# A quarter of the LayerNorm column statistics as ScalarE row sums, and output added and stored per two channel groups

## The diff under test

ScalarE takes every fourth image column of the statistics: two activations of 128 values, a Copy and a Square, each with a running sum (`accum_out`) into `act_sums`, after every second group. VectorE keeps three columns of four, and adds one small reduction that puts ScalarE's sums in place. The output tile holds two groups: VectorE adds x to the two groups of a PSUM bank in one instruction, and one DMA stores them, where each group had its own add and store. The work of the boundary is moved into the last four groups of the image before it: channel sums with the second of them, the averaging product and the variance with the third, the deviation and its inverse with the fourth; the parts of all four groups are taken with the first.

```diff
-        ob = sb("out_sb", [P, 2, JG, W])
+        ob = sb("out_sb", [P, 2, 2 * JG, W])
...
+            for u in range(4):
+                lead(G - 4 + u, u, NI > 1, u if NI > 1 else None)
...
-                for u in range(CH):
-                    k = c * CH + u
+                for u in range(CH // 2):
+                    k = c * (CH // 2) + u
                     sp.wait_ge(s_ob, k + 1)
-                    sp.dma_start(out_v[bass.ds(k * JG, JG)].rearrange("a p w -> p a w"),
-                                 ob[:, u % 2]).then_inc(s_st[u % 2], 16)
+                    sp.dma_start(out_v[bass.ds(k * (2 * JG), 2 * JG)].rearrange("a p w -> p a w"),
+                                 ob[:, u]).then_inc(s_st[u], 16)
...
+            def column_sums(n, k, done):
+
+                wait(act, s_asum, done)
+                c, col = k % SPAN // 2, k % SPAN * 2 + 1
+                src = (ring[:, bass.ds((n % 2) * PAIRS + (k // SPAN) * (SPAN * JG), SPAN * JG), bass.ds(col, 1)]
+                       .rearrange("p j w -> p (j w)"))
+                for q, (f, scale) in enumerate(((ACT.Copy, 1.0 / PART), (ACT.Square, PART ** -0.5))):
+                    act.activation(unused[:, q], src, f, scale=scale,
+                                   accum_out=act_sums[:, q:q + 1, bass.ds(c, 1), bass.ds(k // SPAN, 1)]
+                                   .rearrange("p a b c -> p (a b c)")).then_inc(s_asum, 1)
...
+                if last == 3:
+                    deviation(state["n"] + 1)
...
+                if stats_too and (u % 2 and last is None or last == 0):
+                    act.wait_ge(s_part, (k + G - u) * 3 // 2 + 1)
+                    for m in ((1, 3) if last == 0 else (0,)):
+                        column_sums(state["n"] + 1, (k + m) % G, k + m + G - 1)
...
-                for w in range(2):
+                for w in columns:
                     col = k % SPAN * 2 + w
                     dve.bn_stats(...)
...
+            def columns(u, n=1):
+
+                return [w for w in range(2 * n) if (2 * u + w) % 4 != 3]
...
+                dve.tensor_reduce(sums[:].rearrange("p s (c r) -> p s c r", r=4)[:, :, :, 3:4].rearrange("p s c r -> p s (c r)"),
+                                  act_sums[:], AX.X, ALU.add).then_inc(s_sum, 1)
...
-                g, on = gated(k, 10)
-                if on:
-                    dve.wait_ge(s_omm, g + 1)
-                    wait(dve, s_st[s], 8 * (g - s))
-                    dve.tensor_tensor(ob[:, s], o_ps[:, 0:JG * W].rearrange("p (j w) -> p j w", j=JG),
-                                      ring[:, slot(g), :], ALU.add).then_inc(s_ob, 1)
+                g, on = gated(k, 11)
+                if on and s:
+                    q = 1 - u // 2
+                    dve.wait_ge(s_omm, g + 2)
+                    wait(dve, s_st[q], 4 * (g - 2 * q))
+                    dve.tensor_tensor(ob[:, q], o_ps.rearrange("p (j w) -> p j w", j=2 * JG),
+                                      ring[:, slot(g, 2), :], ALU.add).then_inc(s_ob, 1)
+                if last == 1:
+                    channel_sums(state["n"] + 1)
+                elif last == 2:
+                    variance(state["n"] + 1, state["n"])
+                elif last == 3:
+                    inverse(state["n"] + 1)
...
+                        if last == 3 and step == rows_down:
+                            pe.wait_ge(s_momr, 4 * (state["n"] + 1) + 1)
+                            pe.sem_inc(s_pass, 1)
                         step(g, par)
+                if last == 2:
+                    pe.wait_ge(s_wl, k - 8)
+                    pe.sem_inc(s_pass, 1)
+                    moments(state["n"] + 1)
```

More of the change, by code:

```diff
@@ L86, in conv_phase @@
         parts = sb("parts", [P, NCH, W, 6])
+        ACOLS = W // 4
+        act_sums = sb("act_sums", [P, 2, ACOLS, NCH])
+        unused = sb("unused", [P, 2, SPAN * JG], F16)
         means2 = sb("means2", [P, NCH, W, 2])
@@ L118, in conv_phase @@
         s_part, s_sum = sem("parts_ready"), sem("sums_ready")
+        s_asum = sem("act_sums_ready")
         s_mom, s_momr, s_var, s_std, s_stat = (sem("moments_mm"), sem("moments_read"), sem("var_ready"),
@@ L130, in conv_phase, with over_groups @@
         FIRST = 12
-        LAG = 10
-        def over_groups(eng, lead, boundary):
+        LAG = 12
+        def over_groups(eng, lead, boundary, first_moments=lambda: None):
+            first_moments()
             boundary(0)
@@ L137, in over_groups @@
                 lead(k, k % 4, NI > 1)
-            with eng.Fori(FIRST // 4, G // 4) as i:
+            with eng.Fori(FIRST // 4, G // 4 - 1) as i:
                 for u in range(4):
                     lead(i * 4 + u, u, NI > 1)
+            for u in range(4):
+                lead(G - 4 + u, u, NI > 1, u if NI > 1 else None)
             if NI > 2:
@@ L143, in over_groups @@
                     boundary(n)
-                    with eng.Fori(0, G // 4) as i:
+                    with eng.Fori(0, G // 4 - 1) as i:
                         for u in range(4):
                             lead(n * G + i * 4 + u, u, True)
+                    for u in range(4):
+                        lead(n * G + (G - 4 + u), u, True, u)
             if NI > 1:
@@ L181, in load @@
                 if reused:
-                    sp.wait_ge(s_ob, m * CH - 2 * G + CH)
+                    sp.wait_ge(s_ob, (m * CH - 2 * G + CH) // 2)
                     sp.sem_inc(s_pass, 1)
@@ L209, in _ @@
                     load(m, m % 2, False)
-            sp.wait_ge(s_zero, 5)
+            sp.wait_ge(s_zero, 6)
             for c in range(LOADS, max(pieces, default=0)):
@@ L226, in _ @@
             for s in range(2):
-                sp.wait_ge(s_st[s], 16 * (NG // 2))
+                sp.wait_ge(s_st[s], 16 * (NG // 4))
             if scratch:
@@ L235, in _ @@
             pool.memset(zeros[:], 0.0).then_inc(s_zero, 1)
+            pool.memset(parts[:], 0.0).then_inc(s_zero, 1)
             def boundary(n):
@@ L240, in boundary, with lead @@
                 state["n"] = n
-            def lead(k, u, stats_too):
+            def lead(k, u, stats_too, last=None):
                 s, o = u % 2, 1 - u % 2
@@ L287, in _ @@
                 act.dma_start(stage[:, at[k]:at[k] + shapes[k]], t).then_inc(s_const, 16)
-            act.wait_ge(s_zero, 5)
+            act.wait_ge(s_zero, 6)
             for r in (0, 32):
@@ L291, in _, with deviation, first_moments, boundary @@
                 act.dma_start(b_col[r:r + CG, :], bias_cols).then_inc(s_bias, 16)
-            def boundary(n):
+            def column_sums(n, k, done):
[7 more added lines that the diff above has]
+                                   .rearrange("p a b c -> p (a b c)")).then_inc(s_asum, 1)
+            def deviation(n):
                 act.wait_ge(s_var, n + 1)
                 act.activation(std[:], mom[:, 1, :], ACT.Sqrt).then_inc(s_std, 1)
-            def lead(k, u, stats_too):
+            def first_moments():
+                deviation(0)
+            def boundary(n):
+                state["n"] = n
+            def lead(k, u, stats_too, last=None):
                 s, o = u % 2, 1 - u % 2
@@ L332, in lead @@
                         act.activation(XD[0][:, 1 - u // 2], xn[:, 1 - u // 2], ACT.Copy).then_inc(s_xh, 1)
-            over_groups(act, lead, boundary)
+                if stats_too and (u % 2 and last is None or last == 0):
+                    act.wait_ge(s_part, (k + G - u) * 3 // 2 + 1)
+                    for m in ((1, 3) if last == 0 else (0,)):
+                        column_sums(state["n"] + 1, (k + m) % G, k + m + G - 1)
+            state = {}
+            for k in range(1, G, 2):
+                if k % SPAN == 1:
+                    x_loaded(act, k // SPAN * SPAN + (SPAN - 1))
+                column_sums(0, k, k - 1)
+            over_groups(act, lead, boundary, first_moments)
         @block.vector
@@ L339, in _ @@
             dve.memset(limit, CLAMP).then_inc(s_zero, 1)
-            dve.wait_ge(s_zero, 5)
+            dve.wait_ge(s_zero, 6)
             scale = {"up_rows": 2.0, "up_cols": -2.0 * 2.0 ** 0.5, "down_main_neg": -1.0, "down_tail_cols": -1.0}
@@ L361, in _, with part @@
                 n += 3
-            def part(n, k, u):
+            def part(n, k, u, columns):
                 if u == 0:
                     x_loaded(dve, n * G + k // SPAN * SPAN + (SPAN - 1))
-                for w in range(2):
+                for w in columns:
                     col = k % SPAN * 2 + w
@@ L371, in part, with channel_sums @@
                                  .rearrange("p j w -> p (j w)")).then_inc(s_part, 1)
-            def boundary(n):
-                dve.wait_ge(s_part, (n + 1) * (NCH * W))
+            def columns(u, n=1):
+                return [w for w in range(2 * n) if (2 * u + w) % 4 != 3]
+            def channel_sums(n):
+                dve.wait_ge(s_part, (n + 1) * (NCH * (W - ACOLS)))
+                dve.sem_inc(s_pass, 1)
```

(73 more changed lines are left out.)

## The computation

```python
def _ln_c(v, eps=1e-6):                       # over the channels of each pixel
    m = jnp.mean(v, axis=1, keepdims=True)
    s = jnp.var(v, axis=1, keepdims=True)
    return (v - m) / jnp.sqrt(s + eps)

def _L0_conv_ref(x, bias, up_filter, down_filter):
    y = _upfirdn2d_sep(x, up_filter, UP, 1, PADDING, float(UP * UP))   # 64x64 -> 138x138
    y = y + bias[None, :, None, None]
    y = jnp.where(y >= 0, y, y * SLOPE) * GAIN
    y = jnp.clip(y, -CLAMP, CLAMP)
    return _upfirdn2d_sep(y, down_filter, 1, DOWN, (0, 0, 0, 0), 1.0)  # back to 64x64

x = x + _L0_conv_ref(_ln_c(x), L0_conv_bias, L0_conv_up_filter, L0_conv_down_filter)
t = _to_tokens(x)
t = t + _L0_ffn_ref(_ln_t(t), gate_w, gate_b, w1, w3, w2)   # mixture of 64 experts, 8 per token
x = _from_tokens(t, x)
```

## The kernel as it stood

| | before |
|---|---|
| median of 3 runs | 5868.17 us (5865.28 to 5868.62) |
| the profiled execution | 5858.13 us, span 5856.5 us |
| TensorE matmul busy | 5218.7 us (89%) |
| VectorE busy | 4162.7 us (71%) |
| ScalarE busy | 3799.1 us (65%) |
| GpSimd busy | 3868.8 us (66%) |

### One profiled run, no edit

The page is one execution under the profiler, slowest core; times in us unless marked ns, Lnnn a source line. Parts: engine busy times, 40 slices in busy tenths (PEclk is TensorE's granted clock), DMA queues, the critical chain, the costliest instruction groups (busy, mean ns, idle before and its releaser), DMA issues. The chain is left out here.

```text
span 5856.5 us, 175584 instructions
## 1 busy us (share of the span) xinstructions
PE 5218.7 (89%) x61952; PEld 3689.0 (63%) x61953; DVE 4162.7 (71%) x8464; ACT 3799.1 (65%) x6112; POOL 3868.8 (66%) x2980
## 2 busy tenths in 40 slices
PE   4999999999999999998666667999999999999974
PEld 3878788787878888887555553444444444444444
DVE  7999999999999999997999982333333333333321
ACT  4878788787878878886998983444444444444421
POOL 4989899898989989896000005666666666676631
PEclk9999999999999999998888888999999999999986
DMA  7333333333333332223333329999999999999978
GB/s 170 105 101 105 98 109 104 101 105 97 110 93 113 104 99 86 79 80 110 135 136 118 130 98 213 222 209 220 212 217 215 214 218 212 221 209 222 211 164 322
DMA packets 1130405, 891.45 MB, mean 152 GB/s; under 512 B 848946, under 2 KB 915634, under 8 KB 1130292
## 3 DMA queue, kind: packets, MB, share of 16 engines
q1 hardware_dynamic: 1006368, 574.90, 35.4%
q0 software_dynamic: 122304, 314.64, 24.2%
q10 hardware_dynamic: 1620, 0.64, 0.1%
HBM read 382.47 MB, written 440.40 MB: 141 GB/s over the span
## 5 line engine op out<-in xcount | busy, mean ns | idle before, releaser
L248 POOL TENSOR_TENSOR z<-z_leaky,z 128x1242 f16<-128x1242 f32 x512 | 1265.1, 2471 | 241.0 <-ACT z L326 238.8
L1357 POOL DMA_INDIRECT tokens<-e_y,e_scatter_ids x512 | 803.1, 1569 | 501.1 <-ACT e_y L1403 384.1
L315 ACT ACTIVATE z_relu<-z_ps 128x828 f32<-128x828 f32 (+1 forms) x1024 | 702.9, 689 | 421.0 <-PE z_ps L449 421.0
L449 PE MATMUL z_ps<-c_up_cols_hi,v_hi 128*128 128x138 f16 (+1 forms) x5120 | 941.1, 229 | 0.0
L449 PE MATMUL z_ps<-c_up_cols_lo,v_hi 128*128 128x138 f16 (+1 forms) x5120 | 928.5, 224 | 0.0
L449 PE MATMUL z_ps<-c_up_cols_hi,v_lo 128*128 128x138 f16 (+1 forms) x5120 | 928.4, 224 | 0.0
L1458 PE MATMUL e_h_ps<-e_xt_hi,e_w_hi 128*128 128x512 f16 x2048 | 776.9, 379 | 9.3 <-DMA e_xt_lo<-e_rows 9.3
L1458 PE MATMUL e_h_ps<-e_xt_lo,e_w_hi 128*128 128x512 f16 x2048 | 776.9, 379 | 0.0
L1458 PE MATMUL e_h_ps<-e_xt_hi,e_w_lo 128*128 128x512 f16 x2048 | 776.8, 379 | 0.0
L431 DVE SCALAR_TENSOR_TENSOR z_leaky<-z_ps,z_relu 128x828 f32<-128x828 f32 (+1 forms) x1024 | 767.7, 791 | 6.7 <-ACT z_relu L315 6.7
L412 DVE TENSOR_TENSOR z_leaky<-z_leaky,v_ps 128x1242 f32<-128x1242 f32 x512 | 738.8, 1443 | 41.9 <-ACT v_hi L303 36.8
(11 more groups left out here) (229 smaller groups left out, 15501.6 us busy)
## 6 DMA issues: line engine op xcount, KB each, us to landing
e_w_f<-w_dram SPq DMA_DIRECT2D x192, 512.0 KB, 6.1
normed_rows<-zeros SPq DMA_DIRECT2D x132, 576.0 KB, 4.9
tokens<-zeros SPq DMA_DIRECT2D x132, 512.0 KB, 4.7
x_ring<-x_dram SPq DMA_DIRECT2D x128, 512.0 KB, 4.1
out_dram<-out_sb SPq DMA_DIRECT2D x512, 128.0 KB, 2.0
normed_rows<-r_rows SPq DMA_DIRECT2D x28, 1152.0 KB, 4.4
r_xs<-out_dram SPq DMA_DIRECT2D x31, 1024.0 KB, 5.1
tokens<-r_xt SPq DMA_DIRECT2D x28, 1024.0 KB, 6.5
```

Source lines behind the costliest of these rows:

```text
L248: pool.tensor_tensor(ZD[1][:, o].rearrange("p a b -> p (a b)"), zk[:, o], ZD[0][:, o].rearrange("p a b -> p (a b)"), ALU.subtract).then_in ...
L315: act.activation(zr[:, a:b], z_ps[:, a:b, 0:3 * UP], ACT.Relu, scale=0.2).then_inc(s_zr, 1)
L449: return pe.matmul(dst, a, b, start=first, stop=False, skip_group_check=True)
L1357: pool.indirect_dma_start(xtok, bass.IndirectOffsetOnAxis(ap=scatter_ids[:, s, t:t + 1], axis=0), yb[:, s, t], None, compute_op=ALU.add).t ...
```

## A guess before measuring

It took VectorE to bound the convolution, with ScalarE and TensorE close behind; 62 us from 448 groups, 28 us from boundaries and 4 us at the start made 94 us less, so 5775 us, from 5735 to 5830.

## Timing with the edit

The edit cost 0.79% of the run time.

The changed kernel took 5911.74 us (median of 4 runs, 5910.69 to 5913.58) against 5866.73 us before (4 runs): a ratio of 1.0079, 95% interval 1.0067 to 1.0092. It is slower by 45 us, outside the predicted range and on the other side.

A forecast was written before the change was run, and what follows sets the result against it.

The forecast's parts named there:

- What bounds the kernel: Convolution, first seven images: VectorE sets the pace at 5.11 us a group; in the last image ScalarE and TensorE, 4.88 us.
- VectorE's relief: Convolution groups: fewer column statistics and a merged add save VectorE 0.22 us a group, putting it at 4.89 us.
- the price of the activations: ScalarE ahead of v_hi: two activations a pair of groups, about 0.35 us each, estimated from 0.33 us for 160 elements.
- the closeness of the two engines: Convolution groups: with VectorE level with the last image's floor, 4.97 us expected instead of 4.89, saving 0.14 us a group.
- the merged add: VectorE, each pair of groups: two adds of 0.42 us become one, saving about 0.12 us a pair.
- The rival of the prediction: Summing activations far dearer, by an extra instruction or Square's table load: 1.5 us more a group, near 6300 us; slower 0.07.
- The relief of VectorE by the statistics: VectorE, each two groups: one of four column statistics goes, saving 0.33 us of the 0.66 for two.
- The boundary: Between images: work spread over the last four groups removes most of 4.3 us idling, 4 us at seven boundaries, 28 us.
- The start of the kernel: At the start: some 4 us of statistics go as well.

## Afterwards

### Why the prediction was wrong

**The main cause: two instructions at a place in ScalarE's queue that lies in a closed chain.** ScalarE's row sums, 0.82 us for two groups, were put ahead of v_hi, ScalarE's float16 copy of the first product, for which VectorE's clip (the limit at 256) waits. The chain goes from a leaky ReLU over z and v_hi on ScalarE, the clip, the low parts, the statistics and the leaky step on VectorE, and the product of TensorE into the same PSUM banks, back to the leaky ReLU two groups on. In the trace of the changed kernel its three stretches take 4.29, 4.51 and 1.64 us, and at each hand-over the next engine was waiting; a pair took 10.43 us, against 10.19 us before. With the same sums issued after w_hi, the copy of the third product, where ScalarE idled 1.1 to 1.2 us for TensorE, a pair took 10.02 us and the kernel 5824.35 us in place of 5911.74 us. With the sums and no merged output the pair stayed at 10.43 us and the kernel took 5901.19 us, so the merged output is not the cause.

**What bounds the kernel: right in the main for before, and the wrong thing to go by.** The prediction had VectorE as the limit at 5.11 us a group and priced the change by VectorE's relief. VectorE did get relief: it ended up waiting 0.40 us in each pair for v_hi. By subtraction the chain without the sums is an estimate of 9.62 us, hidden behind VectorE's 10.19 us; with 0.82 us more it is longer than VectorE's work, and sets the pace. The trace of the kernel before shows how little room there was. ScalarE's v_hi and VectorE's clip for two groups:

```profile
811.98 0.81 ACT L303 ACTIVATE v_hi<-v_ps 128x576 f16<-128x576 f32 x1
812.82 1.45 DVE L412 TENSOR_TENSOR z_leaky<-z_leaky,v_ps 128x1242 f32<-128x1242 f32 x1
...
816.49 0.81 ACT L303 ACTIVATE v_hi<-v_ps 128x576 f16<-128x576 f32 x1
817.88 1.44 DVE L412 TENSOR_TENSOR z_leaky<-z_leaky,v_ps 128x1242 f32<-128x1242 f32 x1
```

In one group of a pair, the one in which ScalarE makes x_hi, the float16 copy of the normalized x, ahead of v_hi, the clip started 0.03 us after v_hi had ended; in the other, where the sums were put, 0.58 us after it (0.56 to 0.68 us from 780 to 980 us). The 0.82 us of the sums exceed this room by 0.14 to 0.26 us, and a pair grew by 0.25 us, which agrees with the chain.

**The failed step: the price of the activations.** The prediction named the place, ahead of v_hi, and a cost of about 0.35 us each. The cost was nearly right: 0.41 us each, made of a 0.42 us activation and a 0.19 us read of the accumulator that overlap. But for the closeness of the two engines it added only 0.08 us a group (4.97 us in place of VectorE's 4.89 us), and so expected 0.14 us saved, where the group came to 5.22 us, 0.12 us lost against 5.09 us in the same stretch before. The whole 0.82 us belonged into the chain, and the room for it could be read from the rows of a pair before. Over the 7 images that have statistics beside them, 64 groups each, 0.12 us a group is about 55 us.

**The relief was put too high as well.** With the sums out of the way a group took 5.01 us, 0.08 us less than before and not 0.22 us: the merged add gave nothing and the statistics two thirds of their term, as told below.

**The rival of the prediction, summing activations that are far dearer than plain ones, did not come.** An extra instruction there was, the read of the accumulator, but two sums with their reads took 0.82 us. A table load for each Square there was not: the convolution has two loads of 1.28 us, one ahead of the first sum and one ahead of the first Sqrt, at 59.64 us, and none from there to the last sum at 2404 us. The price that it was given does not add up either: 1.5 us for each of 448 groups are 672 us, which put on the forecast make about 6450 us, not 6300.

The Trainium skill (ScalarE: Activation LUTs, What ACT_TABLE_LOAD costs) has an activation with immediate operands at 186 ns and 0.833 ns an element, which is an estimate of 293 ns for 128 elements and of 319 ns for 160. The trace agrees for the plain copy of 160 elements, at 328 ns, but the summing one, which also reads its values 64 apart, took 418 ns and the read 190 ns more; the measurement decides, and no run here parts the sum from the spacing.

**The merged add saved nothing.** It was to save 0.12 us a pair. With it alone a pair took 10.24 us, 0.05 us more than before, and the kernel 5867.41 us. The clip must wait for the end of the leaky step just ahead of it in VectorE's queue, and starts 1.64 us after its start, where an add in between starts after 1.41 us. The short add had stood in that wait. From the starts in 780 to 980 us, leaky step to clip took 1.79 us a group on average before and 1.82 us with one add for two groups. Moving x_hi as well out of ScalarE's path left the pair at 10.24 us, so this wait is VectorE's own.

**The relief of VectorE by the statistics came to two thirds where ScalarE had room.** One bn_stats less a pair was to save 0.33 us; between the run with all columns on VectorE (10.24 us) and that with the sums moved (10.02 us) it was 0.22 us.

**The boundary gave two thirds.** It was to give 4 us at each of seven, 28 us. An image took 335.3 us before and 340.5 us after; 64 groups at the steady pace are 325.9 and 333.8 us of that, so the boundary's surplus fell from 9.4 to 6.7 us, 2.7 us each and 19 us in all. The channel sums still stand in VectorE's queue in one piece, ahead of the clip for which all others wait:

```profile
707.31 0.54 DVE L424 TENSOR_REDUCE sums<-parts 128x64 f32<-128x256 f32 x1
707.77 1.33 DVE L425 TENSOR_TENSOR means<-parts 128x256 f32<-128x256 f32 x1
709.14 0.63 DVE L428 SCALAR_TENSOR_TENSOR means<-parts,means 128x256 f32<-128x256 f32 x1
709.80 0.42 DVE L431 TENSOR_REDUCE sums<-means 128x64 f32<-128x256 f32 x1
710.25 0.22 DVE L433 TENSOR_REDUCE sums<-act_sums 128x32 f32<-128x64 f32 x1
710.39 1.44 DVE L474 TENSOR_TENSOR z_leaky<-z_leaky,v_ps 128x1242 f32<-128x1242 f32 x1
```

These rows of VectorE in the changed kernel hold the clip back by 3.1 us. The start of the kernel gave 2 us, where 4 us were predicted: with its share of the columns done, VectorE waited 1.9 us there for ScalarE's last sum (59.76 us).

**What is left open.** The convolution accounts for 35 us: about 55 us lost in the groups, 19 us given back at the boundaries, 2 us at the start. The other 18 us between the two profiled runs, which are 52.5 us apart where the medians are 45 us apart, lie in the routing stage, whose code is the same. From the last leaky ReLU to the first expert product it took 822 us before and 840 us in the profiled run of the changed kernel, 839 us with the sums moved, 826 us with the sums alone and 821 us without sums. Part of it is seen where a loop ends, ScalarE's row of the kernel before and that of the changed kernel:

```profile
3492.62 12.90 ACT L768 ACTIVATE r_past_lo<-r_edges,r_edge 128x257 f16<-128x257 f16 x32 [4.59 <-PEq L1147]
```

```profile
3539.70 12.90 ACT L850 ACTIVATE r_past_lo<-r_edges,r_edge 128x257 f16<-128x257 f16 x32 [10.51 <-PEq L1229]
```

The engine waits 6 us longer for TensorE's sequencer there; from the first to the last of these instructions it took 713.0 us before and 724.7 us in the changed kernel. The two kernels with the long stage moved more packets in one instruction queue (79, against 68 to 72 in the others), which may mean more loading of code, but no run isolates it, and the cause stays open.

### What to carry to other kernels

When work moves to a less busy engine, add up the closed chain that its place in the queue lengthens, over as many steps as the pattern repeats (two groups here), and compare that with the busiest engine's work; the room can be read as the time from the end of the instruction that the new work would delay to the start of the one that waits for it (0.58 us here, for 0.82 us of work). A share of idle time says nothing of where in the queue the idle time is. Put such work right ahead of an instruction that waits for another engine, not ahead of one that another engine waits for; here this alone was 87 us. And before two short instructions are merged, see whether one stands in a wait that will be paid without it.

### What the runs showed of the hardware

A summing activation is followed by an instruction of its own that reads the accumulator, 0.19 us, which the program does not show. At the boundary moved among the groups, two small VectorE operations on 128x64 values took 0.67 and 1.17 us, where they took 0.20 and 0.23 us in the kernel before, with GpSimd idle from 710.66 to 720.12 us. VectorE's rows of the kernel before, then VectorE's and GpSimd's of the changed kernel:

```profile
711.68 0.20 DVE L395 COPY stats<-moments 128x64 f32 x1 [0.20 <-DVE moments L393]
...
712.05 0.23 DVE L398 TENSOR_TENSOR moments<-moments 128x64 f32<-128x64 f32 x1
```

```profile
714.94 0.67 DVE L445 COPY stats<-moments 128x64 f32 x1
715.53 0.21 DVE L446 TENSOR_TENSOR moments<-moments 128x64 f32<-128x64 f32 x1
715.78 1.17 DVE L448 TENSOR_TENSOR moments<-moments 128x64 f32<-128x64 f32 x1
```

```profile
713.18 2.38 POOL L258 TENSOR_TENSOR z<-z_leaky,z 128x1242 f16<-128x1242 f32 x1 [2.31 <-ACT z L355]
715.52 1.35 POOL L266 TENSOR_TENSOR x_less_mean<-x_ring,stats 128x512 f32 x1
```

The copy ends at 715.61, when GpSimd's first operation ends at 715.56, and the second long one at 716.95, when GpSimd's next ends at 716.87. The short one between them (715.53, 0.21 us) ran beside GpSimd's second operation and was not held.

The Trainium skill (SBUF — State Buffer, Who interferes with whom) has VectorE and GpSimd share a port pair that one of them holds for a whole instruction; the two long rows agree with that, the short one between them does not show it, and no run here tests it.
